# Opening loads split in two and reordered, and three places of a one-core transformer-tower kernel put in another order

## The chip, the cores and the metric

The kernel runs on one core of a Trainium2 chip. The metric is the time of one execution on the device in microseconds (us); the median of 3 runs is 623.93 (623.69 to 624.19). The engines are TensorE (PE; PEld is its weight load), VectorE (DVE), ScalarE (ACT), GpSimd (POOL) and SyncE (SP), which issues all transfers here. Each runs its own instructions in order and waits on semaphores for the others.

## What is computed

x has 4 batches of 1024 tokens of width 64. Three layers follow each other; `gamma` is a fixed 1024 x 1024 matrix.

```python
# 1 token mixing without softmax, per batch
q = x @ Wq + bq;  k = x @ Wk + bk;  v = x @ Wv + bv
h = prelu((gamma * (q @ k.T)) @ v @ Wo + bo)
# 2 attention: layernorm, 8 heads of width 8, relative position bias
z = layernorm(h);  q, k, v = split(z @ qkv_w + qkv_b)
h = h + concat(softmax(q * scale @ k.T + bias) @ v) @ proj_w + proj_b
# 3 mixture of experts: layernorm twice, top 2 of 8 experts by logits
xn = layernorm(layernorm(h)) * g + b;  w = top2_softmax(xn @ Wr + br)
h = h + sum_e w[e] * (gelu(xn @ W1[e] + b1[e]) @ W2[e] + b2[e])
```

In this kernel attention runs over the 1024 tokens of a batch, so there are 4 x 8 = 32 heads of 1024 x 1024 scores, counted 0 to 31 (g in the code).

## The kernel before

The order of each engine is written out by hand, one block for each engine, with semaphores between them. PSUM is one tile `ps` of 8 banks. Tokens lie in 8 tiles of 128 for each batch (s or m, 0 to 7).

**Opening.** SyncE issues all loads on one queue (lines 329 to 347). `twice` (line 323) makes a source with a leading dimension of 2 and step 0, so that 64 rows land on 128 partitions in one transfer; tok_w, x of each batch and qkv_w are loaded in this way. VectorE spreads one bias into `bv_b` (line 805), PE folds the weights (lines 1176 to 1181), ScalarE copies them out (line 679), PE projects k, q and v of batch 0 (lines 1194, 1202, 1210). GpSimd meanwhile writes constants with memsets.

**Token stage** (lines 1332 to 1355 on PE, 930 to 949 on VectorE). For each batch b and tile s PE makes scores (line 1230), VectorE multiplies them by gamma (`gate`, line 882), PE sums the product with v (line 1241). Between these steps stand batch b-1's output (`turn_y`, `activate`), its norm (`first_center`, `norm_var`, `norm_scale`; ScalarE squares, line 631; GpSimd's `power`, line 550, gives the inverse root), and batch b-2's q, k and v for the attention (`turn_hn`, `project_qk`, `project_vv` on PE, `leave_hn`, `high_part`, `middle_part`, `leave_vv` on ScalarE, `rest_part`, `low_part` on VectorE), which are split into bfloat16 parts and stored to DRAM by SyncE (lines 418 to 444). After each power GpSimd adds the projection bias to h_all in place (line 567). In batch 0, `small_tables` (line 815) stands on VectorE after the sixth gate and waits for small loads.

**Hand-over.** After the last gate the steps of batches 2 and 3 that are still open are mixed with the row maxima of heads 0 and 1 (`first_maxima`, line 862, on VectorE; `first_scores`, line 1312, on PE). The maxima are split by GpSimd (`split_maxima`), turned by VectorE (line 872), and sent through DRAM by SyncE into the rows of `q_ring`.

**Attention loop.** For each head PE makes the scores by key (line 1389), ScalarE the exponentials (line 728), PE the values (line 1404), while PE and VectorE make the scores by query and the row maxima of the head two further on. `WITHIN` (line 1474) places the projection and the norm and logits of batches 0 to 2 at (u, s) in the last pass, where u = 2 and 3 are heads 30 and 31.

**Exit.** VectorE runs the residuals and the norms of batches 0 to 2 (line 1020), then copies the logits, PE turns them (`turn_logits(0)`, line 1594), VectorE chooses the experts (lines 1107 to 1111), and only then PE runs the 32 units of the experts (up, spread, down).

Of the kernel before, what the change touches and what calls it, by code (L numbers as in the profile page):

```python
# [11 lines left out]
def vit_tower_kernel(nc, x_t, gamma_t, tok_pack, aug_pack, up_pack, wide_pack, b2_rows, rpb_rev, out):  # L12
# [6 lines left out]
    P = 128  # L19
# [38 lines left out]
    with ctx:  # L58
# [53 lines left out]
        inv_d = sb("inv_d", [P, NT], fp32)  # L112
        eps_s = sb("eps_s", [P, NT], fp32)
        inv_d2 = sb("inv_d2", [P, NT], fp32)
        eps2_s = sb("eps2_s", [P, NT], fp32)
# [19 lines left out]
        varm = sb("varm", [P, 2, NT], fp32)  # L135
# [178 lines left out]

        def up_bank(k):
            return 0 if k % 2 else 2
# [5 lines left out]
        def _(sp):  # L322
            def twice(of):
                return of.rearrange("(o p) n -> o p n", o=1).to_broadcast([2, D, of.shape[1]])

            def load_x(b):
                sp.dma_start(x_rows[:, T * b:T * (b + 1)], twice(x_t[:, T * b:T * (b + 1)])).then_inc(x_loaded[b], 16)

            sp.dma_start(tok_w[:, :], twice(tok_pack)).then_inc(tok_w_loaded, 16)
# [16 lines left out]
            for b in range(2, B):  # L346
                load_x(b)

# [159 lines left out]
        def _(pool):  # L508
# [41 lines left out]
            def power(n):  # L550


                par = n % 2
                over, add = (inv_d, eps_s) if n < B else (inv_d2, eps2_s)
# [1100 lines left out]
```

## Time and profile before

| | us |
|---|---|
| median of 3 runs (lowest, highest) | 623.93 (623.69, 624.19) |
| the profiled execution | 622.3 |
| its span in the profile | 620.5 |
| PE busy | 538.1 (87%) |
| VectorE busy | 459.3 (74%) |
| ScalarE busy | 356.0 (57%) |
| GpSimd busy | 80.9 (13%) |
| mean granted clock of PE, as a share of 2.4 GHz | 0.941 |

The stages, by the start of their instructions: opening 0 to 28, token stage 28 to 132, hand-over 132 to 174, attention loop 174 to 518, routing 518 to 531, experts 531 to 620. Busy time is the time that an engine's instructions take; what an engine waited for stands in brackets behind an instruction, as the idle time before it and the instruction that ended it.

### The profile page before, as it was taken

How to read it: one execution, taken by the hardware profiler on the slowest of the kernel's cores; microseconds unless marked ns; L12 is line 12 of the kernel's file. 1: busy time of each engine (PE TensorE's matmuls, PEld its weight loads, DVE VectorE, ACT ScalarE, POOL GpSimd, SP SyncE). 2: the span in 40 equal slices, each digit the busy share in tenths (PEclk: the TensorE clock that was granted, in tenths of full speed). 3: DMA queues.
4: the chain of work that ended last, by engine and by line, in shares of the span. 5: the costliest groups of instructions: out<-in, count | busy, mean ns of one | idle time of the engine just before them, and what ended most of it. 6: DMA issues, size and time to landing. Idle time of an engine off the chain costs nothing.

```text
span 620.5 us, 12951 instructions
## 1 busy us (share of the span) xinstructions
PE 538.1 (87%) x4236; PEld 177.0 (29%) x4240; DVE 459.3 (74%) x522; ACT 356.0 (57%) x627; POOL 80.9 (13%) x195
## 2 busy tenths in 40 slices
PE   4786989865499999999999999999999884899996
PEld 3322223322122223232322222222222431333221
DVE  2135658585789999999999999999999446465754
ACT  1101112112168888888898888888988553344442
POOL 9500022022010101010101010101010440020100
PEclk9997989895679999999999999999999878799999
DMA  6521007735413232222222222222233000000001
GB/s 170 165 82 55 12 2 221 169 109 171 146 45 82 70 83 72 80 72 77 74 75 75 74 75 74 75 74 76 73 106 113 16 8 29 20 0 18 17 2 33
DMA packets 50915, 46.33 MB, mean 75 GB/s; under 512 B 26085, under 2 KB 38854, under 8 KB 50886
## 3 DMA queue, kind: packets, MB, share of 16 engines
q1 hardware_dynamic: 50886, 45.94, 26.1%
q8 instruction: 18, 0.29, 0.2%
q14 instruction: 11, 0.09, 0.0%
HBM read 29.75 MB, written 16.17 MB: 74 GB/s over the span
## 4 chain that ended last, share of the span: by engine, by line
PE 58%; DVE 5%; ACT 4%; issue 4%; DMA 1%; SPq 1%; ACTq 0%; DVEq 0%
PE ps L1404 20%; PE ps L1389 13%; PE ps L1312 8%; PE ps L1537 5%; PE ps L1563 5%; ACT probs L728 4%; DVE nmax L862 2%; PE ps L1419 2%; PE ps L1393 1%; PE ps L1326 1%; PE ps L1550 1%; DVE probs L1136 1%; PE ps L1444 1%; DMA maxima<-max_t 1%; SPq L413 1%
## 5 line engine op out<-in xcount | busy, mean ns | idle before, releaser
L862 DVE TENSOR_REDUCE nmax<-ps 128x1 f32<-128x1024 f32 x256 | 301.5, 1217 | 23.5 <-PE ps L1312 17.7
L728 ACT ACTIVATE probs<-ps 128x512 f32<-128x512 f32 x512 | 277.8, 597 | 59.1 <-PE ps L1389 49.2
L1404 PE MATMUL ps<-probs,v_ring 128*32 128x256 f32 x2048 | 166.0, 397 | 0.0
L1312 PE MATMUL ps<-k_ring,q_ring 48*128 48x512 bf16 x512 | 104.2, 395 | 19.8 <-DVE nmax L862 19.8
L1389 PE MATMUL ps<-q_ring,k_ring 51*128 51x512 bf16 x512 | 103.8, 389 | 14.6 <-ACT probs L728 13.7
L1389 PEld LDWEIGHTS ps<-q_ring,k_ring 51*128 51x128 bf16 x512 | 30.7, 93 | 125.3 <-issue 85.4
L1404 PEld LDWEIGHTS ps<-probs,v_ring 128*32 128x32 f32 x2048 | 40.6, 108 | 88.3 <-ACT probs L728 48.8
L1136 DVE TENSOR_TENSOR probs<-probs,ps 128x1024 f32<-128x1024 f32 x32 | 39.1, 1220 | 28.9 <-PE ps L1550 25.8
L748 ACT ACTIVATE probs<-ps,wide_w 128x1024 f32<-128x1024 f32 x32 | 35.5, 1113 | 43.5 <-PE ps L1537 42.1
L882 DVE TENSOR_TENSOR gated<-ps,gamma_sb 128x1024 f32<-128x1024 f32 x32 | 38.6, 1218 | 17.4 <-PE ps L1230 13.1
L1241 PE MATMUL ps<-gated,v_s 128*64 128x512 f32 x128 | 36.3, 645 | 16.7 <-DVE gated L882 15.8
L587 POOL TENSOR_TENSOR max_p<-nmax,zeros 128x8 bf16<-128x8 f32 x32 | 6.4, 201 | 302.6 <-DVE nmax L862 279.7
L1230 PE MATMUL ps<-q_t,k_t 64*128 64x512 f32 x128 | 40.0, 707 | 0.0
L1537 PE MATMUL ps<-gamma_sb,up_w 64*128 64x512 f32 x128 | 38.1, 664 | 1.1 <-DVE gamma_sb L1101 1.1
L1312 PEld LDWEIGHTS ps<-k_ring,q_ring 48*128 48x128 bf16 x512 | 26.2, 95 | 32.8 <-DVE nmax L862 27.9
L1563 PE MATMUL ps<-probs,wide_w 128*64 128x512 f32 x128 | 34.5, 618 | 0.4 <-DVE probs L1136 0.4
L640 ACT ACTIVATE k_t<-ps,tok_w 128x1024 f32<-128x1024 f32 x4 | 4.5, 1114 | 42.4 <-PE ps L1194 42.4
L1230 PEld LDWEIGHTS ps<-q_t,k_t 64*128 64x128 f32 x128 | 10.9, 205 | 27.0 <-issue 22.1
L892 DVE TENSOR_TENSOR v_s<-ps,w_fold 128x512 f32<-128x512 f32 x4 | 2.7, 686 | 20.6 <-PE ps L1210 20.6
L717 ACT ACTIVATE o_t<-ps 128x256 f32<-128x256 f32 x32 | 12.3, 383 | 9.9 <-PE ps L1404 9.9
L556 POOL TENSOR_TENSOR varm<-var,inv_d 128x8 f32<-128x8 f32 x8 | 2.5, 317 | 116.7 <-DVE var L847 116.7
L1241 PEld LDWEIGHTS ps<-gated,v_s 128*64 128x64 f32 x128 | 6.5, 137 | 35.2 <-DVE gated L882 19.5
(163 smaller groups left out, 368.3 us busy)
## 6 DMA issues: line engine op xcount, KB each, us to landing
k_ring<-qk_parts SPq DMA_DIRECT2D x64, 96.0 KB, 2.4
q_ring<-qk_parts SPq DMA_DIRECT2D x64, 96.0 KB, 2.4
gamma_sb<-gamma_t SPq DMA_DIRECT2D x4, 1024.0 KB, 20.7
v_padded<-v_pad SPq DMA_DIRECT2D x4, 1024.0 KB, 4.8
v_ring<-v_padded SPq DMA_DIRECT2D x32, 128.0 KB, 3.2
outputs<-o_t SPq DMA_DIRECT2D x32, 128.0 KB
qk_parts<-qk_h SPq DMA_DIRECT2D x8, 384.0 KB, 4.4
x_ring<-bias_parts SPq DMA_DIRECT2D x32, 96.0 KB, 3.0
```

Source lines behind the costliest of these rows:

```text
L728: A.activation(probs[:, s % 4, HALF * j:HALF * (j + 1)], ps[:, key_bank(s, j), :], ACT.Exp).then_inc(exp_done[j], 1)
L748: A.activation(hid[:, k % 2, :], ps[:, bank:bank + 2, :].rearrange("p a n -> p (a n)"), ACT.Gelu, bias=b1_s[:, e:e + 1]).then_inc(gelu_don ...
L862: V.tensor_reduce(nmax[:, par, s:s + 1], ps[:, bank:bank + 2, :].rearrange("p a n -> p (a n)"), AX, ALU.max, negate=True).then_inc(s1_redu ...
L882: V.tensor_tensor(gated[:, s % 2, :], ps[:, 2 * (s % 2):2 * (s % 2) + 2, :].rearrange("p a n -> p (a n)"), gamma_sb[:, s, :], ALU.mult).th ...
L1136: V.tensor_tensor(hid_w[:, k % 2, :], hid[:, k % 2, :], ps[:, 4:6, :].rearrange("p a n -> p (a n)"), ALU.mult).then_inc(hid_scaled, 1)
L1230: last = mm(ps[:, 2 * (s % 2) + j, :], k_t[rows, b % 2, P * s:P * (s + 1)], q_t[rows, b % 2, :], start=True, stop=True)
L1241: last = mm(ps[D * j:D * (j + 1), 4, :], v_s[:, b % 2, s, :], gated[:, s % 2, HALF * j:HALF * (j + 1)], start=(s == 0), stop=(s == NT - 1))
L1312: return mm(ps[:, bank + j, :], q_ring[rows, u, P * s:P * (s + 1)], k_ring[rows, u, HALF * j:HALF * (j + 1)], start=True, stop=(s > 0 or j ...
L1389: last = mm(ps[:, key_bank(s, j), :], k_ring[rows, u, P * s:P * (s + 1)], q_ring[rows, u, HALF * j:HALF * (j + 1)], start=True, stop=not c ...
L1404: last = mm(ps[VC * j:VC * (j + 1), PVB, 0:2 * P], v_ring[:, u, m, :], probs[:, m % 4, 2 * P * j:2 * P * (j + 1)], start=(m == 0), stop=(m ...
L1537: last = mm(ps[:, bank + j, :], up_w[rows, HID * e:HID * (e + 1)], xf[rows, b, :], start=True, stop=True)
L1563: last = mm(ps[D * j:D * (j + 1), 6, :], w2_s[:, e, :], hid_w[:, k % 2, HALF * j:HALF * (j + 1)], start=False, stop=(e == E - 1))
```

## The change

1. The loads with `twice` become two plain transfers of 64 partitions each, and the order becomes tok_w, x of batch 0, the four blocks of gamma, x of batch 1, wide_w, qkv_w, qkv_b, the small tables, x of batches 2 and 3, up_w.
2. The scale and offset of the variance are one VectorE instruction behind the sum; GpSimd keeps the power alone.
3. The four additions of the projection bias to h_all move from behind each power to behind the split of the maxima of head 1.
4. hn of batches 0 to 2 is turned in bank 5 instead of bank 7, with waits to match; the order of PE, VectorE and ScalarE in the hand-over is another.
5. In the last pass the stages of `WITHIN` stand one to four steps earlier, `turn_logits(0)` among them, and GpSimd scales the attention of batches 0 to 2 ahead of the last split instead of behind it.

```diff
-            def twice(of):
-                return of.rearrange("(o p) n -> o p n", o=1).to_broadcast([2, D, of.shape[1]])
+            def load_twice(to, of, done):
+                for j in range(2):
+                    sp.dma_start(to[D * j:D * (j + 1), :], of).then_inc(done, 16)
             def load_x(b):
-                sp.dma_start(x_rows[:, T * b:T * (b + 1)], twice(x_t[:, T * b:T * (b + 1)])).then_inc(x_loaded[b], 16)
-            sp.dma_start(tok_w[:, :], twice(tok_pack)).then_inc(tok_w_loaded, 16)
+                cols = slice(T * b, T * (b + 1))
+                load_twice(x_rows[:, cols], x_t[:, cols], x_loaded[b])
+            load_twice(tok_w, tok_pack, tok_w_loaded)
             load_x(0)
-            sp.dma_start(gamma_sb[:, 0:2, :], gamma_v[:, 0:2, :]).then_inc(gamma_loaded[0], 16)
-            sp.dma_start(wide_w[:, :], wide_pack).then_inc(wide_loaded, 16)
-            sp.dma_start(gamma_sb[:, 2:4, :], gamma_v[:, 2:4, :]).then_inc(gamma_loaded[1], 16)
-            load_x(1)
-            for i in range(2, NT // 2):
+            for i in range(NT // 2):
                 sp.dma_start(gamma_sb[:, 2 * i:2 * i + 2, :], gamma_v[:, 2 * i:2 * i + 2, :]
                              ).then_inc(gamma_loaded[i], 16)
-            sp.dma_start(qkv_w[:, :], twice(aug_pack[0:D, :])).then_inc(aug_loaded, 16)
+            load_x(1)
+            sp.dma_start(wide_w[:, :], wide_pack).then_inc(wide_loaded, 16)
+            load_twice(qkv_w, aug_pack[0:D, :], aug_loaded)
             sp.dma_start(qkv_b[:, :], aug_pack[D:D + 1, :]).then_inc(aug_loaded, 16)
-            sp.dma_start(up_w[:, 0:UPS + E], up_pack).then_inc(up_loaded, 16)
...
             for b in range(2, B):
                 load_x(b)
+            sp.dma_start(up_w[:, 0:UPS + E], up_pack).then_inc(up_loaded, 16)
...
# GpSimd
-                pool.wait_ge(var_ready, n + 1)
-                gp.tensor_tensor(varm[:, par, :], var[:, par, :], over[:, :], ALU.mult).then_inc(vare_ready, 1)
-                pool.wait_ge(vare_ready, n * 2 + 1)
-                gp.tensor_tensor(vare[:, par, :], varm[:, par, :], add[:, :], ALU.add).then_inc(vare_ready, 1)
-                pool.wait_ge(vare_ready, n * 2 + 2)
-                return gp.tensor_tensor(rstd[:, par, :], vare[:, par, :], half_pow[:, :], ALU.pow)
+                pool.wait_ge(vare_ready, n + 1)
+                gp.tensor_tensor(rstd[:, par, :], vare[:, par, :], half_pow[:, :], ALU.pow).then_inc(rstd_ready, 1)
...
+            split_maxima(0, 0)
+            split_maxima(0, 1)
+            for b in range(B):
+                bias_residual(b)
+            with pool.Fori(1, G // 2 - 1) as g2:
                 for v in range(2):
...
+                    split_maxima(g2, v)
+            split_maxima(G // 2 - 1, 0)
...
             for b in range(B - 1):
                 scale_attention(b)
+            split_maxima(G // 2 - 1, 1)
...
# ScalarE, after the token stage
             leave_ret(B - 1)
+            leave_hn(B - 2)
+            high_part(B - 2)
             square(B - 1)
-            for n in (B - 2, B - 1):
-                leave_hn(n)
-                high_part(n)
-                middle_part(n)
-                leave_vv(n)
+            middle_part(B - 2)
+            leave_vv(B - 2)
+            leave_hn(B - 1)
+            high_part(B - 1)
+            middle_part(B - 1)
+            leave_vv(B - 1)
...
# VectorE, in norm_var
+                dve.wait_ge(var_ready, n + 1)
+                V.tensor_scalar(vare[:, par, :], var[:, par, :], 1.0 / D if n < B else (1.0 + EPS) / D,
+                                EPS if n < B else EPS * EPS, ALU.mult, ALU.add).then_inc(vare_ready, 1)
...
# VectorE, after the token stage
+            first_maxima(0, 2)
             activate(B - 1)
             first_center(B - 1)
-            first_maxima(0, 1)
             rest_part(B - 2)
-            first_maxima(1, 2)
             norm_var(B - 1)
+            norm_scale(B - 1)
+            first_maxima(2, 3)
             low_part(B - 2)
-            first_maxima(2, 3)
-            norm_scale(B - 1)
-            first_maxima(3, 5)
+            first_maxima(3, 4)
             rest_part(B - 1)
-            first_maxima(5, 7)
+            first_maxima(4, 8)
+            turn_maxima(0, 0, None)
             low_part(B - 1)
-            first_maxima(7, 8)
-            turn_maxima(0, 0, None)
             first_maxima(8, 2 * NT)
...
# PE, in turn_hn, with turn_bank(n) = 7 for the last batch and 5 for the others
-                pe.wait_ge(q_copied, min(n + 2, B - 1) + 1)
-                if n == B - 2:
-                    pe.wait_ge(y_read, B)
                 if n == B - 1:
-                    pe.wait_ge(hn_t_copied, n)
+                    pe.wait_ge(y_read, B)
+                else:
+                    pe.wait_ge(v_copied, min(n + 3, B))
+                    pe.wait_ge(v_pad_ready, n)
...
# PE, after the token stage
-            turn_y(B - 1)
             first_scores(0, 2)
+            turn_y(B - 1)
             turn_hn(B - 2)
-            first_scores(2, 3)
             project_qk(B - 2)
-            first_scores(3, 4)
+            first_scores(2, 4)
             project_vv(B - 2)
-            first_scores(4, 6)
             turn_hn(B - 1)
-            first_scores(6, 7)
+            first_scores(4, 5)
             project_qk(B - 1)
-            first_scores(7, 8)
+            first_scores(5, 6)
             project_vv(B - 1)
-            first_scores(8, 2 * NT)
+            first_scores(6, 2 * NT)
...
# PE, in the last pass of the attention loop
-            WITHIN = {(2, 2): [(project_attention, 0)], (2, 3): [(project_attention, 1)],
-                      (2, 5): [(project_attention, 2)], (3, 0): [(turn_norm, 0)], (3, 2): [(turn_norm, 1), (logits, 0)],
-                      (3, 5): [(turn_norm, 2), (logits, 1)], (3, 7): [(logits, 2)]}
+            WITHIN = {(2, 1): [(project_attention, 0)], (2, 2): [(project_attention, 1)],
+                      (2, 4): [(project_attention, 2)], (2, 6): [(turn_norm, 0)], (3, 1): [(turn_norm, 1), (logits, 0)],
+                      (3, 3): [(turn_norm, 2), (logits, 1)], (3, 5): [(logits, 2)], (3, 7): [(turn_logits, 0)]}
...
-            turn_logits(0)
             up(0)
```

## Rows read from the trace of the kernel before

**Rows 1.** Page: busy tenths in 40 slices of 15.5 us; PEclk is the granted clock.

```profile
PE   4786989865499999999999999999999884899996
PEclk9997989895679999999999999999999878799999
```

**Rows 2.** Windows, opening: busy time by engine, granted clock, DMA share, GB/s.

```profile
4.00:14.00 10.00, 4.28 (x18) 3.42 (x18) 3.80 (x17) 0.44 (x1) 9.57 (x8) 1.00 0.94 250
14.00:22.00 8.00, 2.50 (x6) 0.82 (x8) 0.00 (x0) 0.38 (x1) 6.79 (x11) 1.00 0.15 55
22.00:28.00 6.00, 6.00 (x28) 3.48 (x26) 0.69 (x1) 1.42 (x2) 2.37 (x4) 1.00 0.96 310
30.00:38.00 8.00, 8.00 (x32) 1.83 (x29) 3.31 (x3) 0.00 (x0) 0.00 (x0) 1.00 0.14 54
```

**Rows 3.** Waits of VectorE, 0 to 61 us: total, times, longest.

```profile
DVE gated L882 <- DMA gamma_sb<-gamma_t: 4.3, 1, 4.3
DVE qkv_w L817 <- DMA qkv_b<-aug_pack: 2.5, 1, 2.5
DVE f_diff L821 <- DMA b_r<-b_rows: 2.2, 1, 2.2
```

**Rows 4.** Timeline of the opening: start, duration, instruction, idle before and releaser.

```profile
2.27 7.07 POOL L526 MEMSET k_ring<- 32x4096 bf16 x2
...
6.18 3.25 DVE L805 COPY bv_b<-tok_w 64x128 f32<-64x128 f32 x1 [4.77 <-DMA tok_w<-tok_pack]
...
19.50 2.08 PE L1194 MATMUL ps<-x_rows,w_fold 64*128 64x512 f32 x4 [5.66 <-DMA x_rows<-x_t]
...
34.09 1.22 DVE L882 TENSOR_TENSOR gated<-ps,gamma_sb 128x1024 f32<-128x1024 f32 x1 [0.79 <-PE ps L1230]
...
39.61 2.35 DVE L882 TENSOR_TENSOR gated<-ps,gamma_sb 128x1024 f32<-128x1024 f32 x2 [4.30 <-DMA gamma_sb<-gamma_t]
...
50.37 2.35 DVE L882 TENSOR_TENSOR gated<-ps,gamma_sb 128x1024 f32<-128x1024 f32 x2
```

**Rows 5.** Timeline: boundary of batches 1 and 2, then a later scaling of hn.

```profile
77.03 0.69 DVE L847 TENSOR_REDUCE var<-sq 128x8 f32<-128x512 f32 x1 [3.03 <-ACT sq L631]
...
78.42 1.66 POOL L560 TENSOR_TENSOR rstd<-vare,half_pow 128x8 f32<-128x8 f32 x1
...
80.06 1.25 POOL L567 TENSOR_TENSOR h_all<-h_all,proj_bb 128x512 f32<-128x512 f32 x1
80.11 1.75 DVE L852 TENSOR_TENSOR hn<-xc,rstd 128x512 f32<-128x512 f32 x1 [0.67 <-POOL rstd L560]
...
83.14 1.57 PE L1241 MATMUL ps<-gated,v_s 128*64 128x512 f32 x4 [2.10 <-DVE gated L882]
...
499.20 0.68 DVE L852 TENSOR_TENSOR hn<-xc,rstd 128x512 f32<-128x512 f32 x1
```

**Rows 6.** Windows, behind that boundary.

```profile
84.00:88.00 4.00, 4.00 (x14) 1.28 (x12) 1.35 (x2) 0.51 (x1) 0.00 (x0) 0.62 0.00 0
```

**Rows 7.** Timeline, end of the hand-over.

```profile
164.26 9.10 DVE L862 TENSOR_REDUCE nmax<-ps 128x1 f32<-128x1024 f32 x8
```

**Rows 8.** Waits of VectorE in the hand-over, 131 to 174 us.

```profile
DVE qk_rest L920 <- ACT qk_h L662: 8.0, 2, 4.4
DVE hn L852 <- POOL rstd L560: 2.1, 2, 1.2
DVE max_t L872 <- POOL max_p L590: 1.6, 1, 1.6
```

**Rows 9.** Timeline of the exit.

```profile
504.16 0.81 DVE L997 TENSOR_SCALAR gamma_sb<-ps,wide_w 128x512 f32<-128x512 f32 x1 [3.68 <-PE ps L1432]
...
516.53 1.07 PE L1404 MATMUL ps<-probs,v_ring 128*32 128x256 f32 x16
...
517.53 0.66 PE L1153 MATMUL ps<-ident,gamma_sb 128*128 128x128 f32 x4
...
529.69 0.96 DVE L1101 COPY gamma_sb<-ps 128x1536 bf16<-128x1536 bf16 x1 [1.62 <-PE ps L1469]
```

**Rows 10.** Windows, last two heads.

```profile
494.00:502.00 8.00, 7.94 (x49) 4.43 (x41) 2.94 (x5) 2.79 (x6) 4.34 (x7) 0.50 0.00 0
```

More of the change, by code:

```diff
@@ L312, in proj_bank, with turn_bank @@
             return 2 if b < B - 1 else 7
+        def turn_bank(n):
+            return 7 if n == B - 1 else 5
         def up_bank(k):
@@ L553, in power, with bias_residual @@
                 par = n % 2
-                over, add = (inv_d, eps_s) if n < B else (inv_d2, eps2_s)
-                pool.wait_ge(var_ready, n + 1)
-                gp.tensor_tensor(varm[:, par, :], var[:, par, :], over[:, :], ALU.mult).then_inc(vare_ready, 1)
-                pool.wait_ge(vare_ready, n * 2 + 1)
-                gp.tensor_tensor(vare[:, par, :], varm[:, par, :], add[:, :], ALU.add).then_inc(vare_ready, 1)
-                pool.wait_ge(vare_ready, n * 2 + 2)
-                return gp.tensor_tensor(rstd[:, par, :], vare[:, par, :], half_pow[:, :], ALU.pow)
-            for b in range(B):
-                power(b).then_inc(rstd_ready, 1)
+                pool.wait_ge(vare_ready, n + 1)
+                gp.tensor_tensor(rstd[:, par, :], vare[:, par, :], half_pow[:, :], ALU.pow).then_inc(rstd_ready, 1)
+            for n in range(B):
+                power(n)
+            def bias_residual(b):
                 h_b = h_all[:, NT * b:NT * (b + 1), :]
@@ L592, in _, with split_maxima, step @@
-            split_maxima(0)
-            with pool.Fori(1, G // 2) as g2:
-                split_maxima(g2)
+            def split_maxima(g2, v):
+                g = g2 * 2 + v
+                pool.wait_ge(s1_reduced[0], g * (NT // 2) + NT // 2)
+                pool.wait_ge(s1_reduced[1], g * (NT // 2) + NT // 2)
+                pool.wait_ge(max_turned[v], g2 + 1)
+                k = g * 3
+                def step(n, ins):
+                    ins.then_inc(max_seq, 1)
+                    pool.wait_ge(max_seq, k + n)
+                p0, p1, p2 = (max_p[:, v, 0:PARTS * NT].rearrange("p (j i m) -> p j i m", j=2, i=PARTS)[:, :, i, :]
+                              for i in range(PARTS))
+                full, rest, zero = (m.rearrange("p (j c) -> p j c", j=2)
+                                    for m in (nmax[:, v, :], max_rest[:, v, :], zeros[:, :]))
+                step(1, gp.tensor_tensor(p0, full, zero, ALU.add))
+                step(2, gp.tensor_tensor(rest, full, p0, ALU.subtract))
+                step(3, gp.tensor_tensor(p1, rest, zero, ALU.add))
+                gp.tensor_tensor(p2, rest, p1, ALU.subtract).then_inc(max_split, 1)
@@ L614, in _ @@
                 scale_attention(b)
+            split_maxima(G // 2 - 1, 1)
             for b in range(B - 1):
                 square_late(b)
-                power(B + b).then_inc(rstd_ready, 1)
+                power(B + b)
             scale_attention(B - 1)
             square_late(B - 1)
-            power(2 * B - 1).then_inc(rstd_ready, 1)
+            power(2 * B - 1)
             exp_gap(1)
@@ L803, in _ @@
             V.memset(sq[:, :, :], 0.0).then_inc(warm_ready, 1)
-            dve.wait_ge(tok_w_loaded, 16)
+            dve.wait_ge(tok_w_loaded, 2 * 16)
             V.tensor_copy(bv_b[:, :], bv_c[0:D, :].to_broadcast([D, P])).then_inc(bv_spread, 1)
-            for m, value in ((half_pow, -0.5), (inv_d, 1.0 / D), (eps_s, EPS), (inv_d2, (1.0 + EPS) / D),
-                             (eps2_s, EPS * EPS), (zeros, 0.0)):
-                V.memset(m[:, :], value)
+            V.memset(half_pow[:, :], -0.5)
+            V.memset(zeros[:, :], 0.0)
             V.memset(qk_scale[0:D, :], SCALE)
@@ L1171, in _ @@
             warm(WARM[0])
-            pe.wait_ge(tok_w_loaded, 16)
+            pe.wait_ge(tok_w_loaded, 2 * 16)
             pe.wait_ge(ident_ready, 1)
```

56 lines of the change are left out of this document (17 added, 39 removed).

## The prediction

> **What bounds the kernel now.** I read the page's slices first. TensorE (PE) is nearly full from slice 16 to slice 30, the attention loop, and its granted clock is at the upper of its two levels (2.4 GHz) there; the low digits stand in the token stage (slices 0 to 10) and around slices 30 to 33 [rows 1]. The attention loop is not touched by the diff, so whatever the change brings lies ahead of it, at its entry and at its exit. So I read those three places: DMA share by stretch and the timeline for the opening, one batch boundary of the token stage, VectorE's waits in the hand-over, the timeline of the last two heads.
>
> The opening is bound by loads. While the 16 DMA engines have other work they move 250 to 310 GB/s; when only the doubled loads (line 324: one transfer whose source has a leading dimension of 2) are left, the busy share is 0.14 to 0.15, about 2 of 16 engines, and 54 to 55 GB/s [rows 2]. x of batch 0 is such a load: PE stands 5.66 us for it before the first projection at 19.50. gamma's third block waits behind the next one (4.30), and the small tables' loads arrive late (2.47 and 2.15) [rows 3, 4].
>
> **The opening, part by part.** The fold of the weights waits for the copy bv_b, which starts at 6.18 when tok_w lands, lasts 3.25 us for a small tile and ends at 9.43, just behind the second k_ring memset of GpSimd (two of 3.5 us, from 2.27 to 9.34) [rows 4]. I read this as the copy waiting for the GpSimd instruction in flight. tok_w is 129.5 KB, 2.4 us at 55 GB/s and 0.5 us at 250, so it should land near 4.2; the copy then waits for the first memset only (2.27 + 3.53 = 5.80) and ends near 5.9. That is 3.5 us; bounds 0 (held by both memsets, as now) and 5.4 (not held at all). The wait of 5.66 for x goes: x is 512 KB, 2.0 us at 250 GB/s behind tok_w, landing near 7, and PE asks for it only at 13.84 - 3.5 = 10.3. So the first projection starts 9.2 us earlier. gamma's four blocks follow at once, 4 MB or 16.4 us at 250 GB/s, the third in place by about 18; gate 4 is due at 36.2 (two us after the gate at 34.09) less 9.2 = 27. Its stall of 4.30 falls to the usual 0.8, of which 2.5 reaches the end of gate 5, as that one was ready and ran behind it [rows 4]. The tables then ask at 30.2 for the last of 5.7 MB, in place at 2.5 + 22.8 = 25.3: the waits 2.47 and 2.15 go, 4.6 us. Sum 9.2 + 2.5 + 4.6 = 16.3. Lower bound 12.8 (bv_b as late as now), upper 18.5 (bv_b free and PE at its upper clock earlier). What is late next is the tables' own VectorE work, some 3.8 us between gates 5 and 6, for which PE still stands. x of batches 2 and 3, up_w and the bias are wanted tens of us later. SyncE issues six instructions more; x of batch 1, wide_w and gamma now queue in another order, but none was held by anything but the two-engine queue.
>
> The trace shows no 64-partition load beside the doubled ones. The Trainium skill, "DMA: Bandwidth & Descriptors", section "Rules for kernel authors", speaks against the edit: two transfers to the two halves of the partitions serialize, and one over all 128 is to be preferred. It holds this against a 128-partition transfer on all engines, which the one removed here was not; taken literally the opening would keep its time, and the sum would be the second rival's.
>
> By rows, the half loads cost the sum something only if x lands after 10.3, which is 512 KB in the 7 us from 3.3 on, or under about 75 GB/s; the rows' ends are 54 and 310 [rows 2]. I take 250, the rate of all engines on plain loads.
>
> **The batch boundaries of the token stage.** After var (ends 77.72) GpSimd does two small products, then the power from 78.42 to 80.08, and then adds the bias to h_all (1.25) at the very moment when VectorE scales hn: hn takes 1.75 us, against 0.68 where nothing runs beside it [rows 5]. The new VectorE scale (128x8, about 0.2 us, in place of the two products) lets the power start about 0.35 earlier, and moving the bias add gives back 1.07. It costs the gate behind it 0.2 us, which hn's wait hides. So hn ends 1.4 earlier. PE's stand of 2.10 at 83.14 falls to 0.7; behind it PE works 4.0 us at a granted 0.62, of which 1.5 is the low clock [rows 6]. With the stand at 0.7 I expect no fall of the clock. Two boundaries: 2 x (1.4 + 1.5) = 5.8; lower bound 2.8, if the clock falls all the same.
>
> The four bias adds (4 x 1.25 = 5.0 us) now queue on GpSimd behind the second split of the maxima, and ahead of the third. The third is due a full head (10.3 us) after the second, so they are covered; if not, VectorE's transpose would be late, at most 5 us once.
>
> **The hand-over.** VectorE is the chain here: 16 row maxima of 1.14 to 1.22 us with the last two batches' norms between them, the last eight from 164.26 to 173.36 [rows 7]. It stands 8.0 us for the high part of q and k (3.6 and 4.4), 2.1 for the power and 1.6 for the split [rows 8]. Three edits take the first 3.6 away: hn of batch 2 is turned in bank 5 and no longer waits until VectorE has read y out of bank 7, ScalarE copies it ahead of square(3), and one row maximum more stands ahead of rest_part(2). The scale of batch 3 now follows its variance at once, so nothing hides its power: about 1.8 in place of 0.9. In exchange hn(3) is ready some 4 us earlier in the order; rest_part(3) has three operations ahead of it (3.6 us) for a chain that lasted 2.3 + 4.4 = 6.7, less one score: about 1.5 in place of 4.4. The power of batch 2 costs 0.6, the split 1.25, the first score 0.85. Idle 11.7 becomes 6.0, which is 5.7; hn(2) and hn(3) give 2 x 1.07 less 2 x 0.2 for the new scale, together 7.4; I take 0.4 off for waits on scores that this count cannot resolve at the low clock. Taken: 7.0; bounds 4 and 9. The maxima of head 0 go out by SyncE 7 us earlier and are back before the second eight row maxima end, so that DMA stays hidden; low_part(3) moves behind the turn, and its store behind that, wanted only by heads of the last batch.
>
> **The exit.** From 503 to 530 the chain is norm of batch 2, logits, turn, routing, and the last step is the copy at 529.69 that PE's MoE loop waits for. Everything behind the turn at 517.53 is serial. hn(0) is done at 499.88 and its turn stands four steps later, so VectorE waits 3.68 until 504.16 and centres batch 2 only then; the turn of the logits stands behind 1.07 us of value products [rows 5, 9]. Pulling the stages one to four steps forward removes the 1.07 and most of the 3.68: I take 4.0. Lower bound 1.0; upper 6.5, if PE also avoids part of the 8 us at granted 0.50, of which 4.0 is the low clock [rows 10]. GpSimd now scales batches 0 to 2 ahead of the last split; 3.8 us of work started when the inverse sums land, some 4 us before that split is due. If they land late, the split and the last head's scores wait, at most 3.8.
>
> **Sum.** 16.3 + 5.8 + 7.0 + 4.0 = 33.1. The profiled execution took 622.3 (span 620.5 and 1.8 around it), so 589.2; the median of the runs is 1.6 above it, 623.93 - 33.1 = 590.8.
>
> **Rivals.**
> - The bv_b copy stays behind both memsets and the clock falls at the boundaries as now: 33.1 - 3.5 - 3.0 = 26.6 gained, 597.3. For it: nothing in the trace shows the copy being let in between the two memsets. Against: it was let in between the second and the next one, at 9.34.
> - The half loads do not spread: the opening keeps its time, and only 16.8 is gained, 607.1. For it speaks only that the rows show no such load; against it that every load without the leading 2 ran with a share near 1.
> - Slower than before. Place: the entry of the attention loop, which PE reaches at the low clock. There half of the time is lost (7.94 of 8 us busy at 0.50 in the stretch of [rows 10]). If the new order of the hand-over left PE too idle to get back up, each us of the loop would lose half; it decides from 66 us on, where the whole 33 is eaten; with 80 us it would be 590.8 + 40 = 630.8. Against it: PE's load in the loop is unchanged and the clock came back within one slice [rows 1].
>
> **How the numbers follow.** Forecast 0.62 (590.8, its own range 585 to 595), first rival 0.25, second 0.08, slower 0.02; the rest, 0.03, lies a little above the second. The range runs from the upper bounds together, the exit's at 6 (18.5 + 5.8 + 9 + 6 = 39.3, so 584.6), to between the first and the second rival: 584.5 to 601. A measurement of this kernel can tell about 0.2%, 1.25 us. Faster 0.97, same 0.01, slower 0.02.
>
> **What would show it.** The first projection near 10.3 and a DMA share near 1 until about 25; bv_b ending at 5.9 with 3.5 us less; no wait for gamma or for the tables; hn at 0.7 us everywhere and no granted clock under 0.9 in the middle token batches; VectorE's wait for the high part under 2 us and the last eight row maxima ending 29 us earlier than now, near 144 (23 with the first rival); the routing starting some 4 us earlier relative to the end of head 29. It is wrong if x still lands after 15, or if PE's clock stays low behind the hand-over.

## The result and the profile after

The changed kernel takes 588.01 us (median of 10 runs, 587.02 to 589.22) against 624.06 beside it: a ratio of 0.9418, 95% interval 0.9391 to 0.9444. The forecast was 590.8. The profiled execution took 587.15 us, span 585.3; its span is 35.2 us shorter than before. One run of e9 (595.20) and four runs of the kernel before beside the experiments (629.03 to 630.27) were in the chip's slower state and are left out of the times below. Read at eight points of the two timelines, from the span's start:

| point | before | after | earlier by | added here |
|---|---|---|---|---|
| first projection starts | 19.50 | 10.21 | 9.3 | 9.3 |
| gate 0 of batch 0 starts | 28.46 | 17.16 | 11.3 | 2.0 |
| gate 6 | 50.37 | 31.74 | 18.6 | 7.3 |
| gate 8 (batch 1's first) | 57.50 | 36.65 | 20.9 | 2.2 |
| gate 31 (batch 3's last) | 129.75 | 103.09 | 26.7 | 5.8 |
| last eight row maxima end | 173.36 | 138.89 | 34.5 | 7.8 |
| head 28's inverse of the sums starts | 470.11 | 435.45 | 34.7 | 0.2 |
| turn of the logits starts | 517.53 | 482.34 | 35.2 | 0.5 |

Opening 20.9, token stage 5.8, hand-over 7.8, attention loop 0.2, exit 0.5. The page's slices of after (14.6 us each), as in [rows 1]:

```profile
PE   7999898558999999999999999999999994999996
PEclk9999999865999999999999999999999597999999
```

The low digits of the opening and of the token stage are gone; those of the hand-over (slices 7 to 9), of the exit (31) and of the experts' start behind the routing (33) are still there.

The opening in windows (columns as in [rows 2]):

```profile
4.00:14.00 10.00, 8.00 (x26) 4.21 (x26) 2.41 (x13) 1.55 (x2) 9.58 (x8) 1.00 0.99 364
14.00:20.00 6.00, 5.37 (x36) 2.89 (x36) 3.05 (x3) 0.69 (x1) 5.07 (x9) 1.00 1.04 319
20.00:26.00 6.00, 6.00 (x26) 1.46 (x24) 3.54 (x3) 0.00 (x0) 4.11 (x6) 1.00 1.04 255
26.00:32.00 6.00, 6.00 (x26) 1.62 (x26) 4.81 (x17) 1.12 (x1) 0.00 (x0) 1.00 0.07 19
```

The mean busy share of the 16 DMA engines stays near 1 until 26 us, and no window up to there has the 0.14 to 0.15 of [rows 2]. The clock column needs care here: the trace's record of the granted clock begins at 14.7 us in after and at 29.0 before, and a window ahead of that prints 1.00 without a measurement. Timeline of the opening:

```profile
3.59 2.27 DVE L806 COPY bv_b<-tok_w 64x128 f32<-64x128 f32 x1 [2.18 <-DMA tok_w<-tok_pack]
...
10.21 2.08 PE L1199 MATMUL ps<-x_rows,w_fold 64*128 64x512 f32 x4
12.21 1.97 PE L1207 MATMUL ps<-x_rows,w_fold 64*64 64x512 f32 x4
...
15.02 1.11 PE L1215 MATMUL ps<-w_fold,x_rows 64*128 64x64 f32 x16
...
31.74 2.35 DVE L889 TENSOR_TENSOR gated<-ps,gamma_sb 128x1024 f32<-128x1024 f32 x2
...
33.02 1.08 PE L1246 MATMUL ps<-gated,v_s 128*64 128x512 f32 x4 [0.15 <-DVE gated L889]
...
36.65 1.21 DVE L889 TENSOR_TENSOR gated<-ps,gamma_sb 128x1024 f32<-128x1024 f32 x1
```

Three rows of before to set beside it: the value projection, PE's wait behind gate 6, and gate 8.

```profile
24.56 1.97 PE L1210 MATMUL ps<-w_fold,x_rows 64*128 64x64 f32 x16
...
51.65 1.97 PE L1241 MATMUL ps<-gated,v_s 128*64 128x512 f32 x4 [4.69 <-DVE gated L882]
...
57.50 1.21 DVE L882 TENSOR_TENSOR gated<-ps,gamma_sb 128x1024 f32<-128x1024 f32 x1
```

Gates 6 and 7 (the row at 31.74) start 18.6 us earlier than in [rows 4]; the waits of [rows 3] for gamma and the small tables do not occur.

The end of batch 0's norm, at the boundary of batches 1 and 2 as in [rows 5]:

```profile
56.18 0.69 DVE L849 TENSOR_REDUCE var<-sq 128x8 f32<-128x512 f32 x1 [3.03 <-ACT sq L629]
...
56.90 0.17 DVE L851 TENSOR_SCALAR vare<-var 128x8 f32<-128x8 f32 x1
...
57.22 1.66 POOL L552 TENSOR_TENSOR rstd<-vare,half_pow 128x8 f32<-128x8 f32 x1 [32.58 <-DVE vare L851]
...
58.91 0.69 DVE L859 TENSOR_TENSOR hn<-xc,rstd 128x512 f32<-128x512 f32 x1
...
60.88 1.08 PE L1246 MATMUL ps<-gated,v_s 128*64 128x512 f32 x4 [0.49 <-DVE gated L889]
```

hn takes 0.69, not 1.75, and PE stands (is idle) for 0.49, not 2.10. VectorE's waits in the hand-over, 98 to 146 us, beside [rows 8]:

```profile
DVE hn L859 <- POOL rstd L552: 2.4, 2, 1.8
DVE qk_rest L927 <- ACT qk_h L660: 1.7, 1, 1.7
DVE max_t L879 <- POOL max_p L583: 1.2, 1, 1.2
```

The exit in windows: two of before, then five of after.

```profile
496.00:500.00 4.00, 3.94 (x24) 2.59 (x23) 1.40 (x3) 0.98 (x2) 2.35 (x2) 0.50 0.00 0
500.00:504.00 4.00, 4.00 (x29) 1.03 (x24) 0.48 (x1) 2.28 (x5) 2.04 (x3) 0.57 0.00 0
```

```profile
452.00:456.00 4.00, 3.86 (x31) 3.00 (x31) 2.24 (x4) 1.08 (x2) 0.50 (x1) 0.88 0.14 36
456.00:460.00 4.00, 4.00 (x26) 1.43 (x25) 2.84 (x5) 2.06 (x4) 0.54 (x1) 0.50 0.02 4
460.00:464.00 4.00, 3.94 (x19) 3.51 (x18) 0.21 (x2) 0.11 (x1) 2.65 (x2) 0.50 0.00 0
464.00:468.00 4.00, 4.00 (x26) 1.46 (x25) 2.01 (x4) 2.17 (x4) 1.64 (x1) 0.50 0.00 0
468.00:472.00 4.00, 3.60 (x35) 1.15 (x34) 2.87 (x5) 2.96 (x6) 1.16 (x1) 0.92 0.00 0
```

In windows of 1 us, PE's granted clock is at the lower level for 10.2 us before (from 493.2 on) and for 13.7 us after (from 455.0 on). From the first output projection to the turn of the logits, one window each of before and of after:

```profile
486.70:517.50 30.80, 28.76 (x227) 13.31 (x223) 14.09 (x23) 14.76 (x28) 11.98 (x14) 0.83 0.04 10
```

```profile
450.80:482.30 31.50, 30.12 (x221) 14.23 (x217) 14.68 (x27) 15.89 (x31) 8.38 (x6) 0.78 0.04 10
```

PE, the first busy column, is busy 28.76 of 30.80 us before and 30.12 of 31.50 after. It is PE's own work that fills the exit, and after it took longer for it.

### The profile page after: what moved, and what is told of

Its sections match the earlier page's. It is cut to its first block, busy times and chain, and to the rows that moved or that the text cites. A ratio compares the mean times of both kernels' runs of the same rounds, so it can differ in the third digit from the quotient of the medians.

```text
span 585.3 us, 12934 instructions
## 1 busy us (share of the span) xinstructions
PE 529.8 (91%) x4236; PEld 173.5 (30%) x4240; DVE 455.4 (78%) x526; ACT 356.4 (61%) x627; POOL 76.9 (13%) x179
## 4 chain that ended last, share of the span: by engine, by line
PE 61%; DVE 6%; ACT 4%; issue 4%; DMA 1%; SPq 1%; POOL 1%; ACTq 0%; DVEq 0%
PE ps L1405 21%; PE ps L1390 14%; PE ps L1315 8%; PE ps L1538 5%; PE ps L1564 5%; ACT probs L729 4%; PE ps L1420 2%; DVE nmax L869 2%; PE ps L1394 1%; PE ps L1329 1%; PE ps L1551 1%; DVE probs L1141 1%; DMA maxima<-max_t 1%; SPq L411 1%; PE ps L1445 1%
## 5 line engine op out<-in xcount | busy, mean ns | idle before, releaser
L1390 PE MATMUL ps<-q_ring,k_ring 51*128 51x512 bf16 x512 | 104.2, 390 | 14.2 <-ACT probs L729 13.5
L1246 PE MATMUL ps<-gated,v_s 128*64 128x512 f32 x128 | 34.5, 617 | 7.2 <-DVE gated L889 6.3
L1235 PE MATMUL ps<-q_t,k_t 64*128 64x512 f32 x128 | 35.8, 639 | 0.0
L1564 PE MATMUL ps<-probs,wide_w 128*64 128x512 f32 x128 | 34.5, 618 | 0.4 <-DVE probs L1141 0.4
L552 POOL TENSOR_TENSOR rstd<-vare,half_pow 128x8 f32<-128x8 f32 x8 | 13.1, 1642 | 93.4 <-DVE vare L851 93.4
L1235 PEld LDWEIGHTS ps<-q_t,k_t 64*128 64x128 f32 x128 | 9.7, 185 | 24.8 <-issue 19.9
L1538 PEld LDWEIGHTS ps<-gamma_sb,up_w 64*128 64x128 f32 x128 | 10.6, 193 | 21.2 <-ACT probs L749 17.1
L1246 PEld LDWEIGHTS ps<-gated,v_s 128*64 128x64 f32 x128 | 6.4, 134 | 25.4 <-DVE gated L889 12.8
```

The source lines that it names most:

```text
L1235: last = mm(ps[:, 2 * (s % 2) + j, :], k_t[rows, b % 2, P * s:P * (s + 1)], q_t[rows, b % 2, :], start=True, stop=True)
L1246: last = mm(ps[D * j:D * (j + 1), 4, :], v_s[:, b % 2, s, :], gated[:, s % 2, HALF * j:HALF * (j + 1)], start=(s == 0), stop=(s == NT - 1))
L1390: last = mm(ps[:, key_bank(s, j), :], k_ring[rows, u, P * s:P * (s + 1)], q_ring[rows, u, HALF * j:HALF * (j + 1)], start=True, stop=not c ...
L1538: last = mm(ps[:, bank + j, :], up_w[rows, HID * e:HID * (e + 1)], xf[rows, b, :], start=True, stop=True)
L1564: last = mm(ps[D * j:D * (j + 1), 6, :], w2_s[:, e, :], hid_w[:, k % 2, HALF * j:HALF * (j + 1)], start=False, stop=(e == E - 1))
```

## The experiments

In short; "exit" is the time from the start of the inverse of the sums in head 28 (head 29 in some of the expectations, which count from 1) to the turn of the logits, "low" PE's time at the lower level in it (twice the sum of 1 less the granted clock over windows of 1 us), both from the one profiled execution of each kernel. The runs are from several chips: e1 to e4 from one, e5 to e8 from a second, e9 to e11 from a third, e12 from a fourth, with 622.0 to 624.9 for the kernel before on them. So times of different chips are best compared by their ratios.

| kernel | time | ratio to before, interval | gate 8 | exit | low |
|---|---|---|---|---|---|
| before | 624.06 | | 57.50 | 47.4 | 10.2 |
| after | 588.01 | 0.942 (0.939 to 0.944) | 36.65 | 46.9 | 13.7 |
| e1 loads only | 601.91 | 0.964 (0.959 to 0.969) | 35.90 | 50.2 | 17.1 |
| e2 halves, old order | 603.87 | 0.969 (0.963 to 0.975) | 39.17 | 47.4 | 10.2 |
| e3 old hand-over | 594.65 | 0.953 (0.948 to 0.958) | 36.85 | 47.7 | 17.1 |
| e4 old exit | 590.81 | 0.947 (0.943 to 0.951) | 35.50 | 50.2 | 17.1 |
| e5 after, again | 587.96 | 0.945 (0.941 to 0.949) | 35.70 | 46.9 | 13.7 |
| e6 bias adds back | 591.59 | 0.953 (0.947 to 0.960) | 36.73 | 46.8 | 13.7 |
| e7 memsets later | 586.45 | 0.943 (0.937 to 0.949) | 35.59 | 47.3 | 13.7 |
| e8 projections two apart | 585.24 | 0.941 (0.936 to 0.946) | 36.71 | 45.7 | 10.2 |
| e9 three apart | 584.63 | 0.940 (0.931 to 0.949) | 36.55 | 44.0 | 3.4 |
| e10 halves of projections | 585.67 | 0.942 (0.934 to 0.949) | 35.92 | 43.3 | 0 |
| e11 more zero matmuls | 586.38 | 0.941 (0.934 to 0.947) | 36.38 | 47.5 | 13.7 |
| e12 halves, norm earlier | 585.81 | 0.940 (0.935 to 0.945) | 36.39 | 45.3 | 6.8 |

**e1. The loads alone, on the kernel before.**

```diff
-    sp.dma_start(x_rows[...], twice(x_t[...])).then_inc(x_loaded[b], 16)
+    load_twice(x_rows[:, cols], x_t[:, cols], x_loaded[b])
     ...   # tok_w and qkv_w likewise, the new order, the counts 2 * 16 and 3 * 16
```

> The kernel before with the opening loads of the change and nothing else (half loads, new order, semaphore counts). Theory A, the opening's gain read from the two traces between the start and the gate of row 8 (57.50 to 36.65, 20.9 us): about 603 us, and the first projection near 10.2. Theory B, the prediction's sum of the opening (16.3): about 608 us, with the low clock around gate 8 left as it was before. Rival, the half loads give nothing by themselves: within 1.2 us of 624. If the parts of the change lean on each other (PE faster through the token stage only with the moved bias adds), it comes out between 608 and 624.

It gained 21.8 us (623.69 to 601.91), and gate 8 starts 21.6 earlier: theory A, and more than 16.3. The opening's gain needs no other edit. The profile has a second answer. At the boundary where PE stood 2.10 us before [rows 5], this kernel has the old order of the norm and the same stand:

```profile
58.51 1.75 DVE L852 TENSOR_TENSOR hn<-xc,rstd 128x512 f32<-128x512 f32 x1 [0.67 <-POOL rstd L560]
...
61.55 1.08 PE L1241 MATMUL ps<-gated,v_s 128*64 128x512 f32 x4 [2.11 <-DVE gated L882]
```

Before, the four matmuls behind that stand took 1.57 and a granted 0.62 followed [rows 5, 6]; here they take 1.08, and gate 18 follows gate 16 by 3.54 us, not 4.98. So a stand of 2.1 us there does not by itself bring the clock down, and at this boundary the loads alone gave the 1.4 us of low clock back. At the next boundary e1 recovered only 0.4 (gate 24 to gate 26: 4.88 before, 4.49 here, 3.55 after): there a stand of 2.03 us was followed by the lower level, from 88.2 to 91.6. The same stand, then, went with a fall at one boundary and not at the other.

**e2. Half loads in the old order, on the kernel before.**

```diff
     sp.dma_start(gamma_sb[:, 0:2, :], ...)
     sp.dma_start(wide_w[:, :], wide_pack)
     ...   # the order of before, only with load_twice
```

> The kernel before with every doubled load split in two halves but all loads in the old order. Theory A, the split is what counts and the order is worth nothing: within 1 us of the run with split and order, about 603. Rival, the order is needed too: gamma's third block (then behind wide_w and x of batch 1) or the tables (then behind up_w) still hold the opening, which costs between 2.5 and 7 us of the gain: 606 to 610. In its profile: DMA share near 1 from 4 us until the last block, first projection near 10.2 in both cases.

The split carries most, the order 3.3 us in the profiles: gate 8 at 39.17 against 35.90 with both. The time, 603.87, is 2.0 over e1, between the two theories, and the intervals overlap. The order without the split was not run. gamma no longer makes anyone wait, but the tables' loads, behind up_w and x, still do. VectorE's waits, 0 to 42 us:

```profile
DVE f_diff L823 <- DMA b_r<-b_rows: 2.4, 1, 2.4
...
DVE qkv_w L819 <- DMA qkv_b<-aug_pack: 0.6, 1, 0.6
```

**e3. The changed kernel with the old hand-over** (the bank of the turns, the order of the last two batches on PE, VectorE and ScalarE).

```diff
-    first_maxima(0, 2)
     activate(B - 1)
     first_center(B - 1)
+    first_maxima(0, 1)
     rest_part(B - 2)
     ...   # PE and ScalarE likewise
```

> The changed kernel with the old hand-over (bank 7 for all turns of hn and y, old order of the last two batches on TensorE, VectorE and ScalarE). By the two traces the hand-over gave 7.8 us between gate 31 and the end of the last eight row maxima: about 595.8. By the prediction's count 7.0: 595.0. Rival, part of it is given back at the entry of the attention loop (the maxima's way through SyncE): under 4 us, at most 592.

6.7 us slower than e5 by the medians, 5.0 by the ratios. From gate 31 to the end of the last eight maxima it takes 41.7 us, 35.8 in after, 43.6 before: the bank and the orders, undone together here and not told apart, gave 5.9, and the remaining 1.9 came with the norms' own edits. A small part of the 5.9 can be the clock: PE's low stretch in the hand-over lasted 44.3 us here and 27.3 in after, and two executions of after's code with 27.3 and 34.1 (after, e5) differ by 0.35 on this stretch. The rival, a gain given back at the loop's entry, has the wrong sign: here the lower level lasted until 155.0, 10 us into the loop, and the loop took 2.0 more than in after. The waits for the high part are back as in [rows 8]:

```profile
DVE qk_rest L921 <- ACT qk_h L657: 8.1, 2, 4.5
```

**e4. The changed kernel with the old exit.**

```diff
-    WITHIN = {(2, 1): [(project_attention, 0)], (2, 2): [(project_attention, 1)], ...
+    WITHIN = {(2, 2): [(project_attention, 0)], (2, 3): [(project_attention, 1)], ...
+    turn_logits(0)
     up(0)
     ...   # the other stages too; on GpSimd the last split ahead of the scaling
```

> The changed kernel with the old places of the exit's stages on TensorE and the old place of the last split on GpSimd. Theory A (by the two traces): TensorE is full from the first output projection to the turn of the logits (31 us with under 1 us of idle time), so the order of the stages in it is worth about 0.5 us: 587.5 to 589. Theory B, the prediction's step (the chain of waits between VectorE, GpSimd and TensorE sets the pace): about 4 us slower, 592. Rival C: the early stages cost more at the low clock than they save, and the old order is faster: 585 to 587.

Between theories A and B: 2.9 us slower than e5 by the medians, 1.2 by the ratios, whose intervals overlap, and 3.3 by the exits of the profiles (50.2 against 46.9). So in the profiles undoing the edit costs nearly what the prediction gave it, although before and after differ by 0.5. What differs is the clock: the same old order has 17.1 us at the lower level here and 10.2 before. From the first projection to the turn, e4:

```profile
452.60:485.80 33.20, 31.58 (x227) 15.09 (x223) 14.62 (x26) 14.73 (x28) 10.74 (x8) 0.74 0.04 10
```

Two pairs of the table part order from clock. e3 and e4 have the same low time (17.1) and opposite orders: 47.7 and 50.2, so the order is worth 2.5. The kernel before and e4 have the same order, and 10.2 and 17.1 us of low clock: 47.4 and 50.2, so 6.9 us of it cost 2.8 in the old order, 0.41 for each us. After and e3 share the new order, with 13.7 and 17.1: 46.9 and 47.7, so there 3.4 us cost 0.8, or 0.24 for each us. As an estimate from these four profiles, the new order at 10.2 us of low clock would take 46.1: the order would then be worth 1.3, and the 3.5 us more of low clock took 0.8 of it back, which leaves the 0.5 seen, as it must in this reckoning. Nor need the 17.1 hold in each execution of e4: the fastest of its six runs, 587.94, had a mean granted clock of 0.958, the profiled one, 591.02, had 0.945.

**e5. The changed kernel again.**

> The changed kernel once more, unaltered, as the base for the three runs beside it on the same chip: 587 to 589 us. For the theory that the clock's stretches at the exit differ between executions of one and the same order (in the four kernels with the old order looked at so far TensorE stood at the lower level for 10.3, 10.3, 13 or 17 us there), its own low stretch at the exit need not be the 13.5 us of the profile of after: between 10 and 17 us, the span moving with it by half the difference. If it is always 13.5, the stretch belongs to the order.

587.96, and again 13.7 us at the lower level, as in e6, e7 and e11; with the old hand-over ahead of the same exit it was 17.1. So the low time of the exit repeated where the same order was run again behind the same hand-over. It is not fixed by the order alone: the old order has had 10.2 (before, e2) and 17.1 (e1, of it 3.4 ahead of the projections, and e4). Gate 0 started at 16.20 here and 17.16 in the profile of after: 1 us between executions of the same code. The record of the clock begins at 12.7 here and at 14.7 there, so the time from which PE's matmuls took their shorter durations differed.

**e6. GpSimd's bias adds back beside the scaling of hn.**

```diff
     for n in range(B):
         power(n)
+        bias_residual(n)
     ...   # and no longer behind the split of the maxima of head 1
```

> The changed kernel with GpSimd's bias adds put back behind each batch's power, beside VectorE's scaling of hn; the variance stays on VectorE. Theory A (prediction): hn takes 1.75 in place of 0.69 us again, four times, 1.07 each on the path, so at least 3.2 us for the three boundaries of the token stage and up to 4.3 with the last batch, and 1.4 more for each boundary at which the clock falls again: 591 to 595. Theory B, the bias add costs nothing, because hn was late through the power alone: within 1 us of the run beside it.

3.6 us slower than e5, and all four runs (from 590.91) above all six of e5 (up to 588.33) on the same chip: theory A at its lower end.

```profile
58.93 1.26 POOL L558 TENSOR_TENSOR h_all<-h_all,proj_bb 128x512 f32<-128x512 f32 x1
58.99 1.75 DVE L857 TENSOR_TENSOR hn<-xc,rstd 128x512 f32<-128x512 f32 x1
...
62.02 1.08 PE L1244 MATMUL ps<-gated,v_s 128*64 128x512 f32 x4 [1.55 <-DVE gated L887]
```

hn is back at 1.75 and PE's stand at 1.55 (0.49 in after), 1.06 more. By the gates it costs 1.06 in batch 1, 1.08 in batch 2 and, from gate 31 to the last eight maxima, 1.25 against e5: 3.4 together. The granted clock stays at 1.00 from the start of its record to 113.8 us, so the slower hn costs its own time and no low clock.

**e7. GpSimd's large memsets behind the copy bv_b.**

```diff
+    pool.wait_ge(bv_spread, 1)
     for m, value in ((k_ring[UPPER // 2:UPPER, :, :], 1.0), ...
```

> The changed kernel with GpSimd's two k_ring memsets (3.5 us each) held back until VectorE's copy bv_b is done. Theory A (prediction: the copy waits for the GpSimd instruction in flight): bv_b starts at 3.6 as now but takes under 0.5 us in place of 2.27, the fold and the first projection start about 1.8 us earlier (8.4 in place of 10.2), and the kernel is up to 1.8 us faster, about 586.2. Rival B: the copy takes 2.27 us of its own; nothing moves. Rival C: the first projection then waits for x, whose halves land later than 8.4: gain under 0.5.

```profile
3.58 0.22 DVE L808 COPY bv_b<-tok_w 64x128 f32<-64x128 f32 x1 [2.17 <-DMA tok_w<-tok_pack]
...
3.93 7.07 POOL L526 MEMSET k_ring<- 32x4096 bf16 x2 [1.70 <-DVE bv_b L808]
...
8.83 2.08 PE L1201 MATMUL ps<-x_rows,w_fold 64*128 64x512 f32 x4 [0.61 <-DMA x_rows<-x_t]
```

The copy takes 0.22 us where no memset runs, 2.27 in after, where it starts during the first memset, and 3.25 before, where it starts during the second [rows 4]: it was held. The Trainium skill, "SBUF — State Buffer", section "Who interferes with whom", names a copy among the VectorE instructions that can want the port pair shared with GpSimd, of which the first to start keeps it for its whole instruction. The trace agrees: in after the copy ended at 5.86, and the first memset at 5.81 (2.27 and half of 7.07). Of theory A's gain a part arrives. x lands at 8.8, 0.6 late; the first projection starts 1.4 earlier; and gate 0 starts at 16.10, only 0.1 before that of e5. But PE reached its shorter durations later than in e5: the record of the clock begins at 14.1 here and at 12.7 there. In e11, where it begins at 14.2, gate 0 starts at 16.90, so beside a kernel with an equal start of that record the gain is 0.8. The time, 586.45, is 1.5 under e5, with runs (585.29 to 588.55) that overlap those of e5 (587.29 to 588.33), so the whole kernel's gain is likely and not settled.

**e8, e9, e10. The three output projections further apart.** Each is 2 us of PE; the diff of e10, whose halves follow six steps in turn:

```diff
-    WITHIN = {(2, 1): [(project_attention, 0)], (2, 2): [(project_attention, 1)], (2, 4): ...
+    WITHIN = {(2, 1): [(project_half, 0)], (2, 2): [(project_half, 1)], (2, 3): [(project_half, 2)], ...
```

> The changed kernel with the three output projections of the exit two steps apart, not side by side, and the stages behind them one step later: (2,1), (2,3), (2,5); norms' turns at (2,7), (3,2), (3,4); last logits (3,6); their turn (3,7). Theory A: TensorE is full there and the fall of its granted clock during the projections is what keeps the exit from its gain; if the spread keeps the clock at the upper level, the turn of the logits comes up to 6 us earlier, about 582; if it shortens the low stretch by 3 us, 586. Theory B: the clock falls all the same, and the time is within 1 us of the run beside it. Theory C: the chain of norms is the bound, and one step later costs about 1.2 us: 589.

> The changed kernel with the output projections three steps apart: (2,1), (2,4), (2,7), norms' turns at (3,1), (3,3), (3,5), last logits and their turn at (3,7). In the run with two steps between them the turn of the logits came 1.2 us earlier counted from head 29's inverse, and the low stretch was 10.2 in place of 13.4 us. Theory A (distance between the projections sets the length of the low stretch): it is 7 us or none, the turn 2 to 5 us earlier than in the changed kernel: 583 to 586. Theory B (the fall follows TensorE's emptier stretch ahead of the first projection, whatever comes after): the low stretch stays at 10 to 13, and the last norms, now late, cost about 1 us: 587 to 589.

> The changed kernel with each output projection cut into its two halves (1 us of TensorE each), one half behind each step from (2,1) to (2,6); norms' turns at (2,7), (3,2), (3,4), last logits (3,6), their turn (3,7). Theory A (what keeps the clock up is attention work between the projections): low stretch under 10 us or none, 582 to 585. Theory B (the fall follows the emptier stretch ahead): low stretch 10 to 13 as with whole projections, 585 to 588.

The low time shrinks with the distance, 13.7, 10.2, 3.4, 0, and the exit with it: 46.9, 45.7, 44.0, 43.3 us. One window each of e8, e9 and e10, from the first projection to the turn:

```profile
451.00:481.30 30.30, 28.66 (x221) 13.42 (x217) 14.67 (x27) 15.79 (x31) 8.38 (x6) 0.83 0.04 10
```

```profile
451.00:479.30 28.30, 25.77 (x221) 11.67 (x217) 14.11 (x26) 16.08 (x31) 8.39 (x6) 0.94 0.04 11
```

```profile
452.00:479.40 27.40, 24.31 (x221) 11.23 (x217) 15.65 (x27) 15.85 (x31) 8.41 (x7) 1.00 0.04 12
```

The same matmuls keep PE busy for 30.12 us in after and 24.31 in e10. In e10 it stands longer (3.1 us against 1.4): with the clock up the chain of norms is late, 1.46 of it for hn of batch 0. Theory A of all three holds for the clock of the profiled executions. For the times it is weaker. e8 (585.24) is 2.7 under e5 on the same chip, with one of six runs above all of e5. e9 and e10 (584.63 and 585.67) have e11 beside them on their chip, whose exit has 13.7 us of low clock as in after: 586.38, so 1.8 and 0.7 under it. e10's theory A named 582 to 585 and is missed by its time. The intervals of the ratios overlap as well, so that these kernels beat after is likely and not settled.

**e11. Nine zero matmuls in place of five at the start.**

```diff
-    WARM = (5, 2, 2)
+    WARM = (9, 2, 2)
```

> The changed kernel with nine in place of five of the zero matmuls with which TensorE starts, which fills most of the 2.04 us in which it stands before the fold of the weights. In the changed kernel the matmuls' durations drop to those of the upper level at about 13 or 14 us. Theory A (the rise follows how long TensorE has worked without a stand): it comes up to 3 us earlier and gate 0 about 1 us earlier (15.2 in place of 16.2), 1 us off the time. Theory B: nothing moves, within 1 us of 588; the kernel is at most 0.2 us slower where the extra matmuls end behind the fold's start.

Theory B for the clock: PE's stand before the fold is 0.33 in place of 2.04, the record of the clock begins at 14.2, between those of e5 and after (12.7 and 14.7), and gate 0 starts at 16.90, between theirs (16.20 and 17.16). The time, 586.38, is 1.6 under the 588 of the theory, on another chip; by the ratios (0.941 and 0.945) the intervals overlap.

**e12. e10 with VectorE's norms in another order.**

```diff
-    (add_residual, 2), (scale, 0), (variance, 1), (norm_affine, 0), (center, 2),
+    (scale, 0), (variance, 1), (add_residual, 2), (center, 2), (norm_affine, 0),
```

> The kernel with halved output projections, and VectorE's exit in another order: the scaling of hn of batch 0 and the variance of batch 1 ahead of the residual of batch 2, and that batch's centring right behind its residual. In the kernel with halves TensorE kept the upper clock through the exit but stood 1.46 us for hn of batch 0 (at 465.72) and 0.47 for that of batch 2. Theory A (VectorE's order makes these waits): both go, the turn of the logits comes 1.5 to 1.9 us earlier counted from head 29's inverse (41.5 in place of 43.3): about 584, 4 us under the changed kernel. Theory B (the waits move to the next product of the loop, which ScalarE paces): under 0.5 us.

The time is within 0.2 of e10, as theory B has it, but by neither mechanism. hn of batch 0 now meets GpSimd's square of batch 1 and takes 1.52, PE waits 1.46 as before, and then the clock falls, for 6.8 us. In e10 the same wait was followed by no fall, so the halves do not by themselves keep the clock up. The two instructions:

```profile
463.20 1.04 POOL L603 TENSOR_TENSOR sq<-xc 128x512 f32<-128x512 f32 x1
463.26 1.52 DVE L859 TENSOR_TENSOR hn<-xc,rstd 128x512 f32<-128x512 f32 x1 [1.76 <-POOL rstd L552]
```

## Why the prediction came out as it did

The sum was 33.1 against 36.1 by the medians (624.06 less 588.01). That it came so near is in part luck, as two errors of opposite sign met: the opening gave 4.6 us more than its term, the exit 3.5 less.

- **Opening, 16.3 taken, 12.8 to 18.5 as bounds; 20.9 measured, above the upper bound.** The terms of the sum held: 9.3 for the first projection (9.2), bv_b ending at 5.86 (5.9), 7.3 for gamma and tables between gates 0 and 6 (2.5 + 4.6). x lands at 8.8 (e7), not 7, still ahead of 10.2. Two gains were not in the sum. PE's matmuls take their shorter durations from 14 us on (the value projection 1.11 at 15.02, before 1.97 at 24.56), which is 2.0 by gate 0. And behind gate 6 PE stood 4.69 us ahead of 51.65, with a granted 0.50 from 49.5 to 56.3; now it stands 0.15 ahead of 33.02 and its clock stays up, which is 2.2 by gate 8. The step that failed: I ended the opening at gate 6, and gave the clock a place in the upper bound alone, not in the sum. The rows ahead of 29 us print a granted 1.00 [rows 2], but equal matmuls (2.08 at 19.50, 1.02 at 42.86) show that PE was at the lower level there.
- **Rival "the half loads do not spread": fell.** The Trainium skill, "DMA: Bandwidth & Descriptors", section "Rules for kernel authors", says of a transfer whose outermost dimension holds c copies that it stays on at most c engines. The trace agrees: about 2 of 16 before [rows 2], a share near 1 with the halves. Its other rule, that two half transfers serialize, does not decide against replacing such a transfer: by gate 8 e2 has 18.3 us from the split alone (57.50 less 39.17).
- **First rival, bv_b held by both memsets and the clock falling at the boundaries:** fell. bv_b ended with the first memset, and the granted clock stayed at 1.00 in the middle batches.
- **Batch boundaries, 5.8 taken; 5.8 measured, for another reason in part.** 1.4 per boundary is hn (e6: 1.06 of it the bias add, the rest the variance on VectorE). The low clock's 1.4 at the first boundary, which the step put down to PE's shorter stand, came back in e1 with the stand unchanged; at the second boundary the loads alone gave back only 0.4 of its 1.3. Why the clock fell at the first before is open.
- **Hand-over, 7.0 taken; 7.8 measured.** e3 gives 5.9 for the order (5.7) and leaves 1.9 for the norms (1.7). VectorE's wait for the high part is 1.7 (1.5 forecast). Nothing was given back at the loop's entry. GpSimd's moved work was covered, as taken: the four bias adds run from 140.0 to 145.0, and the third split, at 150.3, starts when its maxima are there.
- **Exit, 4.0 taken, 1.0 to 6.5 as bounds; 0.5 measured.** The failing step: "everything behind the turn is serial", so that pulling the stages forward removes VectorE's 3.68 wait. VectorE waited because PE was full: 28.76 of 30.80 us busy, a row I did not read. Only PE's idle time, the one step by which the first projection moved, and the value products that now stand behind the turn could be gained; at an equal low time that is 2.5 us at 17.1 (e3, e4) and by the estimate under e4 some 1.3 at 10.2. And the bounds let the clock only improve: it got worse by 3.5 us of low time, some 0.8 us of the exit by the same estimate. In the profile of e4, without the edit, the exit is 3.3 us longer. What moves the low stretch between 10.2 and 17.1 stays open.
- **Slower, the clock low in the loop:** the loop's time changed by 0.2 us.

## What to carry to other kernels

A chain of waits between two engines is worth what the third engine's idle time allows: before crediting a reorder, read how busy the in-order engine is over that stretch. A term that runs through a stretch of low granted clock needs bounds on both sides, since the length of that stretch (10.2 to 17.1 us here for one and the same order) can move with work far ahead of it. And a transfer whose source repeats rows by a leading dimension of 2 was better issued as two plain ones here (18.3 us by gate 8 in e2).

## What was not expected of the hardware

- Spreading the output projections between the attention steps, with the same matmuls, took PE's low time in the exit from 13.7 us to none in the profiled execution, while PE was about as busy in both (3.85 of 4 us ahead of the fall in after, from 451 to 455, and 3.94 in e10, from 452 to 456). Its fall in after was not behind a stand. Not every execution need be so: of e10's four runs two had 0.962 as the mean granted clock, the others 0.956 and 0.947, and e12, with the same halves, had 6.8 us.
- The windows print a granted clock of 1.00 where the trace has no record of it yet, up to 14.7 us in after and 29.0 before; in after the four matmuls of L1207 take 1.97 us at 12.21 and 1.08 at 31.80, so PE was at the lower level ahead of it. In the runs with half loads the record begins at 12.2 (e4) to 15.1 us (e3), and gate 0 goes with it, from 16.00 to 17.36. An earlier fold (e7, 14.1) and more zero matmuls (e11, 14.2) lie inside that range.
- A 64x128 copy of 0.22 us took 2.27 or 3.25 beside a GpSimd memset (e7, after, [rows 4]).
